# One decoder layer on one core: the expert rows' sums kept on VectorE in half chunks, and the end of the shared expert cut in halves

### What does this kernel compute?

```python
# x: (4, 1024, 256) f32
x = x + linear_attention(layernorm(x))            # 16 heads, random features
x = x + cross_attention(layernorm(x), ctx_1024)   # 77 context rows
h = layernorm(x)
shared = silu(h @ shared_w_gate.T) * (h @ shared_w_up.T) @ shared_w_down.T   # width 704
shared = shared * sigmoid(h @ shared_gate_w.T)
combine = top2_of_16_normalized(softmax(h @ gate_w.T))
g, u = split(einsum('nd,edf->nef', h, w_gate_up))  # 16 experts, width 128
expert_out = einsum('nef,efd,ne->nd', silu(g) * u, w_down, combine)
return x + expert_out + shared
```

### What was edited?

- GpSimd's sums of the last three chunks are gone. VectorE adds both rows of every token in all eight chunks, each row of a chunk in two halves (128 x 512 instead of 128 x 1024): 32 sums where there were 13 on VectorE and 3 on GpSimd.
- Their places between the strips are new: none before strip 3 of chunk 6, 10 in chunk 6 and 22 in chunk 7. The first of a strip's sums stands between product and low part, the others behind the low part.
- The input of chunk 7 is split after strip 2 of chunk 6 instead of after strip 4 (on ScalarE: after strip 2 instead of 3), ahead of all sums.
- TensorE signals the last chunk's output after tiles 0 and 1, and once more after tiles 2 and 3; VectorE waits for each half, and the last chunk is stored in two transfers of half the size.

```diff
@@ SyncE
-            for c in range(CH):
-                sp.wait_ge(comb, c + 1)
+            for c in range(CH - 1):
+                sp.wait_ge(comb, 2 * c + 2)
                 sp.wait_ge(s_res, TPC * (c + 1))
                 sp.dma_start(tok(out, c), X[:, TPC * c:TPC * c + TPC, :]).then_inc(stored, 16)
-            sp.wait_ge(stored, 16 * CH)
+            sp.wait_ge(comb, 2 * CH)
+            for i in range(2):
+                sp.wait_ge(s_res, TPC * (CH - 1) + 2 * i + 2)
+                sp.dma_start(tok(out, CH - 1)[:, 2 * i:2 * i + 2, :],
+                             X[:, TPC * (CH - 1) + 2 * i:TPC * (CH - 1) + 2 * i + 2, :]).then_inc(stored, 16)
+            sp.wait_ge(stored, 16 * (CH + 1))
@@ GpSimd
-            for c in range(CH - CP, CH):
-                pool.wait_ge(yg_in[c], yg_had[c] + 16)
-                pool.tensor_tensor(YG[c][:, :, 0, :], YG[c][:, :, 0, :], YG[c][:, :, 1, :], ALU.add).then_inc(y_sum, 1)
@@ ScalarE, shared_s
-                    if first and f == 3:
+                    if first and f == 2:
                         rows_gone(1)
                         split_x(u + 1)
@@ TensorE, down_s
+                    if j == 1 and f == NF - 1 and isinstance(u, int) and u == CH - 1:
+                        last.then_inc(d_ps, 1)
                 last.then_inc(d_ps, 1)
@@ VectorE, shared_out
                 for j in range(TPC):
+                    if j == 2 and isinstance(u, int) and u == CH - 1:
+                        dve.wait_ge(d_ps, NF * u + NF + 1)
@@ VectorE
-            def combine(c, w):
+            def combine(c, w, i):
                 dve.wait_ge(yg_in[c], yg_had[c] + 16)
-                xc = X[:, TPC * c:TPC * c + TPC, :]
-                if c >= CH - CP:
-                    dve.wait_ge(y_sum, c - (CH - CP) + 1)
+                xc = X[:, TPC * c + 2 * i:TPC * c + 2 * i + 2, :]
                 if w:
-                    dve.wait_ge(comb1, c + 1)
-                dve.tensor_tensor(xc, xc, YG[c][:, :, w, :], ALU.add).then_inc(comb1 if w == 0 and c < CH - CP else comb, 1)
-
-            sums = [(c, w) for c in range(CH) for w in range(2 if c < CH - CP else 1)]
-            share = (0, 0, 1, 1, 1, 1, 2, 1, 2, 1, 2, 1)
+                    dve.wait_ge(comb1, 2 * c + i + 1)
+                dve.tensor_tensor(xc, xc, YG[c][:, 2 * i:2 * i + 2, w, :], ALU.add).then_inc(comb if w else comb1, 1)
+
+            sums = [(c, w, i) for c in range(CH) for w in range(2) for i in range(2)]
+            share = (0, 0, 0, 3, 3, 4, 3, 4, 4, 4, 4, 3)
...
                     hid_s(u, f, (lambda i=done: combine(*sums[i])) if n else (lambda: None))
+                    if f == 2 and u < CH - 1:
+                        split_x(u + 1)
                     for i in range(done + 1, done + n):
                         combine(*sums[i])
                     done += n
-                    if f == 4 and u < CH - 1:
-                        split_x(u + 1)
                 if u == CH - 1:
-                    dve.wait_ge(comb, CH)
+                    dve.wait_ge(comb, 2 * CH)
                 shared_out(u)
```

More of the change, by code:

```diff
@@ L35 @@
 CB = 6
-CP = 3
 assert CB == CH - 2
@@ L329, in decoder_layer @@
         yg_had = [16] * 3 + [16, 16, 16 * 2, 16 * (CH - 4), 0]
-        y_sum, comb1, comb = sem("y_sum"), sem("comb1"), sem("comb")
+        comb1, comb = sem("comb1"), sem("comb")
         stored = sem("stored")
```

### What does the profiler show before the change?

The page is one execution under the profiler, slowest core; times in us unless marked ns, Lnnn a source line. Parts: engine busy times, 40 slices in busy tenths (PEclk is TensorE's granted clock), DMA queues, the critical chain, the costliest instruction groups (busy, mean ns, idle before and its releaser), DMA issues.

```text
span 687.5 us, 15539 instructions
## 1 busy us (share of the span) xinstructions
PE 650.5 (95%) x6046; PEld 480.4 (70%) x6047; DVE 404.5 (59%) x898; ACT 283.8 (41%) x540; POOL 234.5 (34%) x245
## 2 busy tenths in 40 slices
PE   2999999989999999999998999999999999999986
PEld 2888888855566666657665556888867676766866
DVE  4655456335687867766536883543555565553677
ACT  2344444456555565532324221332334444444311
POOL 4222224000104452231000047777206565566050
PEclk9999999999999999999999999999999999999998
DMA  7941111100301100111110019522315454542863
GB/s 255 357 170 46 43 43 43 43 4 1 128 1 63 62 28 34 62 62 62 62 39 24 0 43 372 200 101 100 109 33 165 144 162 146 162 146 83 344 246 154
DMA packets 41600, 74.64 MB, mean 109 GB/s; under 512 B 6416, under 2 KB 29904, under 8 KB 40528
## 3 DMA queue, kind: packets, MB, share of 16 engines
q1 hardware_dynamic: 34048, 55.76, 23.2%
q0 software_dynamic: 6528, 17.90, 7.2%
q10 hardware_dynamic: 976, 0.33, 0.2%
HBM read 33.91 MB, written 31.67 MB: 95 GB/s over the span
## 4 chain that ended last, share of the span: by engine, by line
PE 80%; DVE 11%; issue 3%; DMA 2%; ACT 2%; POOL 1%; ACTq 0%; DVEq 0%; POOLq 0%; SPq 0%
PE pO L816 26%; PE pK L816 19%; PE pF L816 16%; PE pT L816 11%; PE pT L1298 2%; PE pT L1021 2%; DVE X L1837 2%; DMA BQK<-in_bq 1%; PE pT L836 1%; PE pF L1319 1%; DVE ln_st L1365 1%; DVE ARENA L1375 1%; DMA XN<-rows_y 1%; DVE WQO L1622 1%; DVE ARENA L1468 1%
## 5 line engine op out<-in xcount | busy, mean ns | idle before, releaser
L544 POOL DMA_INDIRECT slots_x<-XN,SLOT x64 | 66.2, 1034 | 68.4 <-DVE SLOT L1722 49.2
L459 POOL TENSOR_SCALAR ln_ve<-ln_mv 128x4 f32<-128x4 f32 x24 | 5.7, 238 | 231.0 <-DVE ln_mv L1369 230.2
L816 PE MATMUL pO<-SPLIT 128*128 128x256 f32 (+2 forms) x456 | 74.6, 311 | 2.7 <-DVE SPLIT L1393 1.4
L816 PE MATMUL pT<-SPLIT 128*128 128x256 f32 (+1 forms) x480 | 74.9, 308 | 0.0
L816 PEld LDWEIGHTS pT<-SPLIT 128*128 128x128 f32 x480 | 65.4, 191 | 10.5 <-issue 5.3
L816 PEld LDWEIGHTS pO<-SPLIT 128*128 128x128 f32 (+1 forms) x456 | 64.6, 191 | 10.3 <-DVE SPLIT L1626 2.1
L816 PE MATMUL pK<-ARENA,XN 128*64 x288 | 65.9, 382 | 2.1 <-DVE XN L1785 1.3
L551 POOL DMA_INDIRECT rows_y<-KVN,DEST x36 | 37.3, 1035 | 52.0 <-ACT KVN L795 43.0
L707 ACT ACTIVATE WQO<-pK 128x512 f32<-128x512 f32 (+1 forms) x48 | 28.3, 595 | 63.7 <-PE pK L816 62.8
L816 PEld LDWEIGHTS pK<-ARENA,XN 128*64 128x64 f32 x288 | 38.0, 137 | 23.2 <-issue 6.3
L816 PE MATMUL pK<-SPLIT 128*128 128x512 f32 x180 | 47.3, 398 | 3.2 <-DVE WQO L1622 2.2
(11 more groups left out here) (238 smaller groups left out, 1506.9 us busy)
## 6 DMA issues: line engine op xcount, KB each, us to landing
slots_x<-ARENA SPq DMA_DIRECT2D x13, 720.0 KB, 6.7
XN<-slots_x SPq DMA_DIRECT2D x18, 520.0 KB, 3.7
X<-in_x SPq DMA_DIRECT2D x8, 512.0 KB, 6.5
XN<-ARENA SPq DMA_DIRECT2D x8, 512.0 KB, 3.3
XT<-ARENA SPq DMA_DIRECT2D x8, 512.0 KB, 3.1
ARENA<-in_wgu SPq DMA_DIRECT2D x2, 2048.0 KB, 14.3
XN<-rows_y SPq DMA_DIRECT2D x4, 1024.0 KB, 8.0
ARENA<-rows_y SPq DMA_DIRECT2D x4, 1024.0 KB, 16.5
```

What stands on the lines that cost most here:

```text
L544: pool.indirect_dma_start(pairs_x, bass.IndirectOffsetOnAxis(ap=SLOT[:, j, t:t + 1], axis=0), XN3T[:, t, 2 * j:2 * j + D + 2], None).then_ ...
L816: return pe.matmul(out_, lhsT, rhs, start=start, stop=stop, **kw)
```

### How fast was the old version?

| | |
|---|---|
| time, median of 3 runs | 691.88 us (690.84 to 692.21) |
| profiled execution, its own time | 689.56 us |
| its span | 687.5 us |
| TensorE busy (matmul) | 650.5 us, 95% |
| VectorE busy | 404.5 us, 59% |
| ScalarE busy | 283.8 us, 41% |
| GpSimd busy | 234.5 us, 34% |
| granted clock of TensorE, mean | 0.995 |

### What was expected?

The prediction took TensorE to bound the last 58 us, with VectorE close behind. Its terms, 1.0 + 2.2 + 0.4 + 0.8 + 0.3 us less some waiting, gave 4.4 us and so 687.5 us, range 686.0 to 690.0 us.

### Did it help?

Run time went down by 0.56%.

The changed kernel takes 687.59 us (median of 4 runs, 687.27 to 688.11), the kernel before in the same comparison 692.05 us: a ratio of 0.9944 with a 95% interval of 0.9930 to 0.9958, that is 2.9 to 4.8 us less. Its profiled execution took 687.79 us, its span is 685.8 us, the mean granted clock 0.995 as before.

A forecast was written before the change was run, and what follows sets the result against it.

The forecast's parts named there:

- the 2.2 us wait: TensorE's wait for a product in the last 58 us, right behind GpSimd's two adds; claimed to go without them.
- the input split ahead of the sums: Chunk 7's input split, moved into time when VectorE still waits for gathered rows; claimed to remove TensorE's 1.0 us wait.
- the end gives 1.1 us: After the last matmul: two output operations behind it instead of four save 0.8 us, the half-size store perhaps 0.3 us.
- TensorE bounds the stretch with VectorE close behind: Last 58 us, chunks 6 and 7: TensorE almost without a pause, idle 4.5 us, all ended by VectorE.
- the last matmul ends 3.5 us earlier: End of chunk 7's matmuls: claimed some 3.5 us earlier, with VectorE keeping up until the last strip.
- some 22 us of VectorE's work: Chunk 7: 22 sums, 12 strip operations and one output on VectorE, claimed to fit inside 28 us of matmuls.
- the predicted wait of about 1 us: Last strip of chunk 7: its low part claimed to come about 1 us behind TensorE, near the 0.7 us before.
- the middle term: Waits for product and low parts under GpSimd's adds: 2.2 us and 0.4 us claimed as gain, less some waiting.
- The strongest way to the other side: Chunk 7's 22 half sums each cost 0.25 us more, ending it 5.5 us later: 693.3 us; slower by over 0.2%: 0.05.

### Why the time fell as predicted, and which steps were off

**The main cause.** The gain is made in three places of the last 58 us, and apart from a shorter store at the very end all of it is VectorE's. In the stretch from the first matmul of the second-last chunk to the end, 58.40 us before and 54.78 us after, 1.23 us come ahead of the last chunk, where its input split no longer holds TensorE's first matmul; 1.22 us come in the last chunk, where GpSimd's adds no longer stop VectorE; and 1.17 us come behind the last low part, where output and store run in halves. The 1.22 us are what is left of 4.4 us that GpSimd's adds cost VectorE before: the greater number of sums takes 1.8 us of them back, and waits for ScalarE in five strips 1.2 us. The largest single effect is the stop by GpSimd. With three adds on GpSimd whose results nobody used, the changed kernel's stretch grew by 3.84 us and its time was 691.65 us, level with the kernel before (ratio 1.0004 instead of 0.9944); VectorE operations that read two tensors from SBUF took 2.88 and 2.29 us instead of 0.69 us under these adds, while one that reads one of its inputs from PSUM kept 0.67 us.

**That GpSimd's adds slowed VectorE, and that the 2.2 us wait would go with them: right.** The wait is gone in the changed kernel, and also when in the kernel before only GpSimd's sums were given to VectorE; that alone shortened the stretch by 1.82 us.

**That the input split ahead of the sums gives 1.0 us: right, a little more.** It gave 1.23 us ahead of the last chunk, in the changed kernel and just so when it was made alone in the kernel before. There the stretch was 1.27 us shorter in all; behind these 1.23 us, a smaller loss under GpSimd's adds (3.8 instead of 4.4 us) and a last strip at a partly lower clock (2.16 us instead of 1.69 us) nearly cancelled.

**That the end gives 1.1 us: right in the sum, off in the parts.** From the last matmul to VectorE's last row it is 1.15 us instead of 1.76 us, 0.6 us where 0.8 us was predicted; from there to the end 2.50 us instead of 3.06 us, 0.56 us where 0.3 us was predicted. The output operations could not start at the first half's signal, because VectorE was still at the last sums. With the last output undone alone, the changed kernel's stretch was 1.26 us longer, apart from a slower clock.

**That TensorE bounds the stretch with VectorE close behind, and that the last matmul ends 3.5 us earlier: wrong.** The last matmul ended 2.45 us earlier in the stretch. The prediction set some 22 us of VectorE's work against 28 us of matmuls of the last chunk. But the first operation of these 22 us, the output of the chunk before, starts only 6.0 us after the matmuls do (657.92 and 651.92 us in the changed kernel), and from there to the last low part TensorE is busy for 19.9 us. At 0.60 us for each half sum and strip operation VectorE has 20.8 us of work there, which does give the predicted wait of about 1 us; but it took 22.48 us. VectorE was busy for 23.61 of 23.70 us of the last chunk already in the kernel before, so what it saved or was given ahead of the last low part counted in full. The wait before the last strip was predicted at about 1 us and measured 2.27 us, and so the middle term (2.2 us and 0.4 us, less some waiting) gave 1.22 us. The term that was mis-sized is VectorE's load with half sums. A half sum was reckoned at 0.60 us; in the first five strips of the last chunk the one between product and low part costs 0.84 us, since it is over before ScalarE has made the high part. Five times 0.24 us is 1.2 us, about the 1.3 us by which the wait was longer than predicted. Besides, four halves cost 0.12 us more than two whole sums. With whole sums in the same places a strip took 3.48 us instead of 3.85 us, the last low part came 0.90 us earlier, and the kernel took 687.08 us.

**The strongest way to the other side, each of the 22 half sums of the last chunk costing 0.25 us more: it did not come.** Half sums behind one another start 0.60 us apart, so none waits for its own first row. Five did cost 0.24 us more, but for ScalarE, which is 1.2 us and not 5.5 us. (Added to the predicted 687.5 us, the 5.5 us make 693.0 us and not the stated 693.3 us.)

**Why putting GpSimd's sums back costs so little.** In the changed kernel it costs 0.92 us of the stretch, while moving them away in the kernel before gains 1.82 us. What counts is what stands before the last low part, from start to start. In the changed kernel the adds cost VectorE 4.0 us there and spare it five half sums, 3.0 us, and 1.00 us is what the last low part came later. In the kernel before they cost 4.4 us, and taking them away puts only two whole sums, 2.27 us, before the last low part; it came 2.12 us earlier. The third sum fell into a wait for TensorE. The gains of the parts do not add up, since each was measured with VectorE at another load.

**The predicted 687.5 us beside the measured 687.59 us.** The stretch accounts for 3.6 us of the 4.46 us between the medians; 3.6 us lies inside the interval of 2.9 to 4.8 us. The part ahead of the stretch, which the change doesn't touch, varies by 2.4 us over the profiled runs; for the two kernels compared here it was 1.9 us shorter before, so that their profiled executions lie only 1.8 us apart (689.56 and 687.79 us). In the two later comparisons the kernel before had medians of 691.32 and 691.43 us, 0.6 to 0.7 us lower. The prediction summed to 4.4 us, 0.8 us more than the stretch gained, so its closeness to the median is partly chance.

**Left open.** VectorE, once idle, started its output 0.50 us after TensorE's matmul in the changed kernel with whole sums and 0.51 us after it in the kernel before without GpSimd's sums, but 0.10 us after it in the kernel before; why, no run shows. Nor was it tried whether more sums ahead of the last chunk, where VectorE is still idle for 2.6 us, would shorten the wait of 2.27 us.

### What carries over to other kernels?

Before work is taken from a second engine or given to it, read how long the first engine's rows are while the second one works: here, in the kernel before, three GpSimd adds, 8.7 us together, stopped VectorE for 4.4 us to spare it three sums, 3.4 us, of which only 2.27 us stood where they mattered. Read who sets the pace in the stretch itself, by busy time against length (23.61 of 23.70 us), and not from the mean over the span, where VectorE had 59%. And compare an engine's work with the time from its own first operation on: the last chunk had 28 us of matmuls, but VectorE could begin only 6 us after they had begun. An operation that is put into a gap to cover another engine's round trip must be at least as long as it: a sum of 0.69 us didn't cover ScalarE's 0.62 us with the signals on both sides, one of 1.22 us did.

### What did the runs show of the hardware?

TensorE's granted clock fell to half, 1.2 GHz, within a short wait near the end, in some executions. In the changed kernel with a whole last output it was 0.50 over the last strip, after a wait of 2.27 us, and the same twelve matmuls took 2.93 us instead of 1.69 us; in the changed kernel itself, after the same 2.27 us, the clock was 1.00. Four of the nine executions with the whole last output had the lower mean clock, 0.989, and took 690.78 to 692.06 us, the other five at most 689.62 us. In the profiled one the slower strip cost 1.2 us on top of the wait. That the wait is what lowered the clock, and what decides between the two groups, is not shown.

By these rows VectorE is stopped by a GpSimd add and not slowed evenly. In the changed kernel with unused adds, three operations of 0.69 us with both inputs in SBUF ran into adds of 2.41, 2.74 and 2.64 us, and each ended 0.55 or 0.56 us after its add, while a VectorE operation with a PSUM input under the third add took its usual 0.67 us.

VectorE operations behind one another start sooner than one lasts: sums of 512 elements last 0.69 us and start 0.60 us apart, sums of 1024 last 1.22 us and start 1.13 us apart. The load of a full VectorE is counted from start to start.
